# Two attention layers: pairs of heads in the linear attention, queries projected transposed, another order of the steps

### What does this kernel compute?

```python
# layer 0
xn = rmsnorm(x, norm_w)
q = (xn @ Wq).reshape(B, T_dec, H, hd)
k, v = (encoder_out @ Wkv) split into (B, T_enc, H, hd) each
q_phi, k_phi = taylor_feature_map(q @ Wqf), taylor_feature_map(k @ Wkf)
linear_out = einsum(q_phi, einsum(k_phi, v)) / (einsum(q_phi, k_phi.sum(axis=1)) + 1e-6)
k_win, v_win = (xn @ Wwin) split into (B, T_dec, H, hd) each
scores = where(allowed, q @ k_win^T / sqrt(hd), min)      # allowed: j <= i and j >= i - 64
x = x + concatenate([linear_out, softmax(scores) @ v_win]) @ Wout
# layer 1
q, k = rope(x @ Wq), rope(ctx @ Wk)                        # 16 heads of 64, even and odd channels turned
attn = softmax(where(mask, q @ k^T / 8, -1e9))
y = layernorm(x + (attn @ (ctx @ Wv)) @ Wo) * gamma + beta
```

### What was edited?

Three things change at once.

In layer 0 the linear scores of a pair of heads are one product over both tiles of a batch, by extra stacks qlin and klin that are read from the scratch with the second head in the upper partitions; the value product over these covers 256 columns. The 1e-6 is added by ScalarE's bias. The window's value products go by pairs of heads, and by halves of a tile (64 tokens) apart, with 64 columns each, so that their output has the layout of the linear one. Both then go through one bank, one reciprocal and one product on VectorE.

In layer 1 the projection makes the queries transposed, pair by pair of heads, 256 tokens wide. ScalarE copies the halves of the pair crosswise into qs, VectorE multiplies by the cosine, GpSimd by the sine and adds; no transposes remain. The channels of Wq and Wk are sorted on the host into even and odd ones.

The list ORDER is another one.

```diff
-    A.xT:0 C.q0:0 B.lin0:0 B.lin1:0 B.s0:0 B.s1:0 A.qk:0 B.d0:0 A.rest:0 A.enc:0 P.v0:1 B.d1:0 C.q1:0 P.v1:1
...
+    A.xT:0 B.s0:0 C.q0:0 B.d0:0 C.q1:0 A.qk:0 A.rest:0 A.enc:0 B.lin0:0 B.s1:0 B.lin1:0 B.s2:0 B.d1:0 A.mid:0
+    B.d2:0 A.lo:0 P.v0:1 A.load:0 C.q2:0 A.emid:0 B.t0:0 A.elo:0 A.vw:0 B.s3:0 C.q3:0 B.lin2:0 B.d3:0 B.t1:0
+    C.s0:0 B.t2:0 B.s0:1 C.d0:0 P.v1:1 C.e0:0 L.load:0 B.lin3:0 B.s1:1 B.t3:0 A.w0:0 B.d0:1 C.n0:0 C.s1:0
+    C.d1:0 B.d1:1 B.s2:1 C.e1:0 C.n1:0 B.lpv:0 B.d2:1 B.pv:0 B.t0:1 C.p0:0 C.s0:1 B.s3:1 C.d0:1 B.t1:1
+    C.e0:1 B.d3:1 P.v2:1 P.k0:0 C.p1:0 A.w1:0 C.s1:1 C.d1:1 B.t2:1 C.e1:1 C.n0:1 C.n1:1 B.t3:1 A.w2:0
+    B.o:0 B.norm:0 P.k1:0 C.y:0 B.pv:1 A.hi:0 C.p0:1 A.rd:0 B.cT:0 C.p1:1 B.o:1 B.norm:1 B.op:0 L.norm:1
+    C.fin:0 C.y:1 B.cT:1 K.kT:1 B.op:1 B.xT:0 P.v3:1 B.xT:1 K.vo:1 C.fin:1
...
@@ sync: the stacks are read @@
+                        for e in range(2):
+                            r = slice(64 * e, 64 * e + KR)
+                            of_e = lambda a: a.rearrange("r (k e) c -> e r k c", e=2)[e]
+                            sp.dma_start(qlin[p][r, :, :], of_e(qi)).then_inc(a_lin[p], 16)
+                            sp.dma_start(klin[p][r, :, S * e:S * e + S], of_e(ki)[:, :, T:T + S]).then_inc(a_lin[p], 16)
@@ tensor @@
-                        for k in range(4):
-                            for e in range(2):
-                                h = 2 * (4 * i + k) + e
-                                last = mm(r[64 * e:64 * e + 64, 128 * k:128 * k + 128], kst[p][0:KS, h, T:T + S],
-                                          qst[p][0:KS, h, j, :, :].rearrange("r e t -> r (e t)"), start=True, stop=True)
+                        for k in range(2):
+                            last = mm(r[:, T * k:T * k + T], klin[p][0:KS, 2 * i + k, :], qlin[p][0:KS, 2 * i + k, :],
+                                      start=True, stop=True)
...
-                        for h in range(H0):
-                            n, q = h // 4, slice(NVO * (h % 4), NVO * (h % 4) + NVO)
-                            last = mm(r[q, 128 * n:128 * n + 128], vw[p][:, j, h, :], pt[:, h, :], start=True, stop=True)
+                        for n, e, o in itertools.product(range(2), range(2), range(2)):
+                            for g in range(4):
+                                k = 4 * n + g
+                                at = ((2 * j + e) * PAIRS + k) * 3 * VC + VC * o
+                                last = mm(r[NVO * g:NVO * g + NVO, 128 * n + W * e:128 * n + W * e + W], vw[p][:, at:at + NVO],
+                                          pt[:, 2 * k + o, W * e:W * e + W], start=o == 0, stop=o == 1)
...
-                            last = mm(r[q, 128 * n:128 * n + 128], vbd[p][:, k, :], wt[:, k, :], start=True, stop=True)
+                            last = mm(r[q, T * n:T * n + T], vbd[p][:, k, :], wt[:, k, :], start=True, stop=True)
...
-                        for n in range(4):
-                            last = tr(r[:, 128 * n:128 * n + 128], oT[:, n, :], ident[:, :])
...
+                            tr(r[:, 128 * n:128 * n + 128], lT[:, n, j, :, :].rearrange("c e t -> c (e t)"), ident[:, :])
...
+                            last = tr(r[:, 256 + 128 * n:256 + 128 * n + 128], oT[:, n, :], ident[:, :])
...
-                        cols = slice(512 * i, 512 * i + 512)
-                        mm3(r, x1U[p][:, j, :], x1L[p][:, j, :], w1q_r[:, 0, cols], w1q_r[:, 1, cols]).then_inc(ring_filled[bank], 1)
-                    if name in ("C.t0", "C.t1"):
-                        i = int(name[-1])
-                        pe.wait_ge(c_qr, b.tile(2, j, i + 1))
-                        for k in range(4):
-                            last = tr(r[:, 128 * k:128 * k + 128], qa[:, i, 128 * k:128 * k + 128], ident[:, :])
+                        xU, xL = (a[p][:, :, :].rearrange("c j t -> c (j t)") for a in (x1U, x1L))
+                        for k in range(2):
+                            cols = slice(256 * n + 128 * k, 256 * n + 128 * k + 128)
+                            last = mm3(r[:, T * k:T * k + T], w1q_r[:, 0, cols], w1q_r[:, 1, cols], xU, xL)
...
@@ scalar @@
-                        cp(qT[:, i, :, :].rearrange("d k t -> d (k t)"), r).then_inc(ring_drained[bank], 1)
+                        wait(act, c_qr, b.at(4, n + 1) - 2)
+                        for e in range(2):
+                            last = cp(qs[64 * e:64 * e + 64, n % 2, :], r[64 - 64 * e:128 - 64 * e, :])
+                        last.then_inc(c_qs, 1)
...
@@ vector @@
-                        v.tensor_scalar(den[:, 0, :].rearrange("t (k e) -> t k e", e=2), lin[:, :, :, HD0], 1e-6, None, ALU.add)
...
-                        v.reciprocal(rden[:, :, :], den[:, :, :]).then_inc(b_den, 1)
...
+                        v.reciprocal(rden[:, :, :].rearrange("t a (k o) -> t (a k) o", o=2), heads[:, :, :, HD0]).then_inc(b_rden, 1)
...
+                        v.tensor_tensor(out=comb[:, :, :].rearrange("t a (k o d) -> t (a k) o d", o=2, d=HD0), in0=heads[:, :, :, 0:HD0],
+                                        in1=by.broadcast_to([128, 2 * PAIRS, 2, HD0]), op=ALU.mult).then_inc(ring_drained[bank], 1)
...
-                        wait(dve, c_qr, b.tile(2, j, i + 1) - 2)
-                        rope(qa[:, i, :], qb[:, i, :], r, cosq[:, j:j + 1, :], sinq[:, j:j + 1, :], 128, ring_drained[bank])
+                        cos = cosT[:, :].rearrange("d (a t) -> d a t", a=1).broadcast_to([128, 2, T])
+                        v.tensor_tensor(out=qT[:, 2 * n:2 * n + 2, :], in0=r.rearrange("d (k t) -> d k t", t=T), in1=cos,
+                                        op=ALU.mult).then_inc(ring_drained[bank], 1)
...
@@ gpsimd @@
-                        g.tensor_tensor(out=qa[:, i, :], in0=qa[:, i, :], in1=qb[:, i, :], op=ALU.add).then_inc(c_qr, 1)
+                        pool.wait_ge(c_qs, b.at(4, n + 1))
+                        g.tensor_tensor(out=part, in0=part, in1=sin, op=ALU.mult).then_inc(c_qp, 1)
                         drained(pool, ring_drained, st, name, j)
+                        pool.wait_ge(c_qp, b.at(4, n + 1))
+                        g.tensor_tensor(out=qT[:, 2 * n:2 * n + 2, :], in0=qT[:, 2 * n:2 * n + 2, :], in1=part, op=ALU.add).then_inc(c_qr, 1)
```

More of the change, by code:

```diff
@@ L48 @@
 KR = SLOTS * HD0
+VC = HD0 + 1
 KS = 112
@@ L172, in filled_before, with filled_last @@
         wait(eng, sems[bank], fill)
+def filled_last(eng, sems, st, name, j):
+    if st.last is not None and st.last.b is not None:
+        bank, fill = st.last.ring(name, j)
+        wait(eng, sems[bank], fill)
 def wait(eng, sem, value):
@@ L204, in build @@
         ident = sb("ident", [128, 128])
[L205 to L209, removed]
+        ident_b = sb("ident_b", [128, 128], BF16)
+        window = sb("window", [128, NJ, 1, 128], BF16)
+        cosT, sinT = sb("cosT", [128, T]), sb("sinT", [128, T])
+        sel = sb("sel", [128, 2])
         big3 = sb("big3", [3, 1])
@@ L239, in build @@
         qst = two("qst", [128, H0, NJ, 2, W], BF16)
-        kst = two("kst", [128, H0, T + S], BF16)
-        vw = two("vw", [128, NJ, H0, NVO])
+        kst = two("kst", [128, H0, T], BF16)
+        qlin, klin = two("qlin", [128, PAIRS, T], BF16), two("klin", [128, PAIRS, 2 * S], BF16)
+        vw = two("vw", [128, NJ * 2 * PAIRS * 3 * VC + NVO - 2 * VC])
         vbd = two("vbd", [128, PAIRS, NVO])
+        eps_col = sb("eps_col", [128, 1])
         mx = sb("mx", [128, H0])
         pw = sb("pw", [128, H0, 128])
-        wt = sb("wt", [128, PAIRS, 128])
+        wt = sb("wt", [128, PAIRS, T])
+        window_f = wt[:, 0, :].rearrange("t (j r) -> t j r", j=NJ)
+        blocks, bd, wkT = wt[:, 1, 0:128], wt[:, 1, 128:256], wt[:, 2, 0:128]
         pt = sb("pt", [128, H0, 128])
-        oT, lT = sb("oT", [128, 4, 128]), sb("lT", [128, 2, 128])
-        den, rden = sb("den", [128, 2, H0]), sb("rden", [128, 2, H0])
+        oT, lT = sb("oT", [128, 2, 128]), sb("lT", [128, 2, NJ, 2, W])
+        rden = sb("rden", [128, 2, H0])
         comb = sb("comb", [128, 2, D])
@@ L294, in build @@
         a_st = [sem(f"a_st{p}") for p in range(2)]
+        a_lin = [sem(f"a_lin{p}") for p in range(2)]
         k_mrow, k_cos, k_kr = sem("k_mrow"), sem("k_cos"), sem("k_kr")
@@ L522, in emit @@
                         if g == 0 and j == 0:
-                            pe.wait_ge(a_st[p], b.same(7 * 16, 7 * 16))
-                        mm(r, ident4[:, 0, :], window[:, j, :, :].rearrange("t h r -> t (h r)"), start=True, stop=False)
+                            pe.wait_ge(a_st[p], b.same(6 * 16, 6 * 16))
+                        mm(r, ident_b[:, :], window[:, j, :, :].broadcast_to([128, 4, 128]), start=True, stop=False)
                         for k in range(4):
@@ L559, in emit @@
                         last.then_inc(ring_filled[bank], 1)
                     if name == "B.o":
+                        if j == 0:
+                            drained(pe, ring_drained, st, "B.lpv", 0, own=bank)
```

(76 more changed lines are left out.)

141 lines of the change are left out of this document (63 added, 78 removed), and 2 rows, old and new, of the table RING.

### What does the profiler show before the change?

The page is one execution under the profiler, slowest core; times in us unless marked ns, Lnnn a source line. Parts: engine busy times, 40 slices in busy tenths (PEclk is TensorE's granted clock), DMA queues, the critical chain, the costliest instruction groups (busy, mean ns, idle before and its releaser), DMA issues.

```text
span 681.9 us, 16717 instructions
## 1 busy us (share of the span) xinstructions
PE 601.0 (88%) x6077; PEld 501.7 (74%) x6077; DVE 598.5 (88%) x1560; ACT 343.7 (50%) x713; POOL 244.9 (36%) x283
## 2 busy tenths in 40 slices
PE   1637899999999999999999999999999999999975
PEld 0525677886878777886878777886878777887854
DVE  6428898999989998999989998999989998999873
ACT  1214554654646554654646554654646554655532
POOL 7102133334243433334242433344242433344343
PEclk9999999999999999999999999999999999999998
DMA  4181726253635326253635326253635326251010
GB/s 131 52 173 46 125 67 105 70 82 84 102 81 91 62 70 105 74 78 83 103 79 92 62 70 106 74 77 84 102 83 85 66 64 111 60 81 40 6 37 8
DMA packets 126518, 54.05 MB, mean 79 GB/s; under 512 B 83046, under 2 KB 123238, under 8 KB 125670
## 3 DMA queue, kind: packets, MB, share of 16 engines
q1 hardware_dynamic: 126438, 52.99, 39.9%
HBM read 28.32 MB, written 16.25 MB: 65 GB/s over the span
## 4 chain that ended last, share of the span: by engine, by line
DVE 68%; PE 13%; issue 10%; SPq 3%; ACT 2%; POOL 2%; DMA 1%; DVEq 0%; POOLq 0%; ACTq 0%
DVE mx L852 10%; DVE pw L859 9%; DVE qb L777 6%; DVE mx L912 6%; DVE qa L771 5%; DVE pex L919 5%; DVE lsum L926 4%; PE ring L621 3%; DVE lo L817 2%; DVE comb L885 2%; PE ring L551 2%; DVE xs L796 1%; PE ring L613 1%; DVE rest L813 1%; DVE rden L876 1%
## 5 line engine op out<-in xcount | busy, mean ns | idle before, releaser
L994 POOL TENSOR_TENSOR qa<-qa,qb 128x512 f32<-128x512 f32 x64 | 81.4, 1277 | 163.8 <-DVE qb L777 163.8
L999 POOL TENSOR_TENSOR pex<-pex,rsum 128x512 f32<-128x512 f32 x64 | 66.2, 1045 | 144.4 <-DVE rsum L929 144.1
L709 ACT ACTIVATE pt<-ring 128x512 f32<-128x512 f32 x128 | 74.1, 602 | 36.3 <-PE ring L544 36.3
L852 DVE TENSOR_REDUCE mx<-ring 128x4 f32<-128x512 f32 x128 | 85.1, 675 | 3.1 <-PE ring L527 2.6
L859 DVE TENSOR_TENSOR pw<-ring,mx 128x512 f32<-128x512 f32 x128 | 86.5, 676 | 1.1
L544 PE MATMUL ring<-ident,pw 128*128 128x128 f32 x512 | 75.7, 274 | 0.2 <-DVE pw L859 0.2
L621 PE MATMUL ring<-vo,pT 128*128 128x128 f32 x512 | 65.1, 281 | 7.2 <-DVE kb L777 4.0
L621 PEld LDWEIGHTS ring<-vo,pT 128*128 128x128 f32 x512 | 61.5, 195 | 10.6 <-DVE kb L777 5.3
L606 PEld LDWEIGHTS ring<-kbd,qT 128*128 128x128 f32 x512 | 67.3, 192 | 2.0
L606 PE MATMUL ring<-kbd,qT 128*128 128x128 f32 x512 | 67.4, 275 | 0.0
L544 PEld LDWEIGHTS ring<-ident,pw 128*128 128x128 f32 x512 | 57.9, 141 | 2.1 <-DVE pex L919 1.5
(11 more groups left out here) (163 smaller groups left out, 1381.1 us busy)
## 6 DMA issues: line engine op xcount, KB each, us to landing
vo<-vpair SPq DMA_DIRECT2D x32, 256.0 KB, 3.5
kst<-stack SPq DMA_DIRECT2D x16, 480.0 KB, 7.0
qst<-stack SPq DMA_DIRECT2D x64, 96.0 KB, 4.2
kst<-stack SPq DMA_DIRECT2D x16, 288.0 KB, 4.8
stack<-hi SPq DMA_DIRECT2D x48, 80.0 KB, 2.1
stack<-hi SPq DMA_DIRECT2D x48, 64.0 KB, 2.0
stack<-mid SPq DMA_DIRECT2D x32, 80.0 KB, 2.1
xa<-in_x SPq DMA_DIRECT2D x16, 128.0 KB, 2.3
```

Of the source, the lines that this page charges most:

```text
L709: nc.scalar.activation(pt[:, 4 * g:4 * g + 4, :].rearrange("r h t -> r (h t)"), r, ACT.Exp, scale=float(HD0) ** -0.5).then_inc(ring_draine ...
L852: v.tensor_reduce(out=mx[:, 4 * g:4 * g + 4], in_=r.rearrange("t (h r) -> t h r", r=128), axis=AX.X, op=ALU.max).then_inc(b_max, 1)
L994: g.tensor_tensor(out=qa[:, i, :], in0=qa[:, i, :], in1=qb[:, i, :], op=ALU.add).then_inc(c_qr, 1)
L999: g.tensor_tensor(out=pex[:, i, :].rearrange("t (h s) -> t h s", s=S), in0=pex[:, i, :].rearrange("t (h s) -> t h s", s=S), in1=rs, op=ALU ...
```

### How fast was the old version?

| | us |
|---|---|
| time, median of 3 runs | 681.38 (681.19 to 682.7) |
| the profiled execution's own time | 683.75 |
| its span in the trace | 681.9 |
| TensorE busy, matmuls | 601.0 (88%) |
| VectorE busy | 598.5 (88%) |
| ScalarE busy | 343.7 (50%) |
| GpSimd busy | 244.9 (36%) |

### What was predicted before the run?

It took TensorE and VectorE to share the limit, with TensorE alone setting the pace after the change: 681 us less 16 of TensorE work less 17 of its idle time gives 648 us, 620 to 672 eight times in ten.

### Faster or slower?

Run time went down by 4.5%.

The changed kernel took 651.08 us (median of 4 runs, 647.16 to 655.18) beside 682.04 us of the kernel before (681.19 to 683.25): a ratio of 0.9545, interval 0.9478 to 0.9612, or 31 us less. The profiled execution took 647.16 us with a span of 645.3 us.

A forecast was written before the change was run, and what follows sets the result against it.

The forecast's parts named there:

- both engines share the limit before: Steady stretch, 300 to 444 us: TensorE busy 135.99 and VectorE 134.83 of 144 us, so a gain needs relief on both.
- VectorE loses over a tenth of its work, 64 us, and stops setting the pace: VectorE: 47.6 us of sine products go, normalisation falls from 29.6 to 13 us; 64 us off in all.
- TensorE then sets the time alone: Changed kernel: with VectorE relieved by 64 us, TensorE alone sets the pace.
- its work falls by 16 us: TensorE: 50 us of query and window-output transposes go, 18 us of value products and 16 us of projection come; net -16 us.
- The value passes, reckoned at +18: Window's value products on TensorE: 1024 more passes with half the columns, between nothing and 34.6 us more; 18 taken.
- the query projection, reckoned at +16: Query projection on TensorE: 384 passes of 256 columns instead of 192 of 512; bound 40 us more, 16 taken for overlap.
- half of TensorE's idle time closes, 17 us: TensorE idles 8 of every 144 us, some 32 us over 580 us of steady work; half closes with VectorE ahead, -17 us.
- ScalarE and GpSimd having room: ScalarE and GpSimd, about half busy in the steady stretch, get longer queues but have room for the moved work.

### Why was the prediction right in its sum and wrong in its terms?

The main cause of the 31 us is VectorE's relief, shown for about 13 us and argued for the rest: VectorE held the time before (68% of the chain of waits), and it lost 61 us of busy time (598.5 to 537.8). With its sine products alone taken off the kernel before, the time fell by 13.4 us; with three quarters of TensorE's query transposes alone taken off, by nothing. Some 20 us more came with layer 0's one normalisation and pairs of heads, where VectorE's part was not isolated. The forecast of 648 us, with its range of 620 to 672, met 651.08, but by luck in its sum. It reckoned by TensorE: 16 us less work and 17 us less idle time. In the traces TensorE's busy time fell by 47 us (601.0 to 554.2) and its idle time over the span rose by 10 (80.9 to 91.1), so two large errors cancelled.

**That both engines share the limit before, by their busy shares of 94%: wrong for TensorE.** With three quarters of the query transposes taken off TensorE alone, 20.8 us of its work, the kernel took 683.58 us, as before. With the sine products taken off VectorE alone it took 669.84, 13.4 us less, and with both 662.75. VectorE held the time, and the next limit stood about 13 us behind it; there TensorE's work counted, for 7 us. The Trainium skill, Perfetto Trace Analysis, section Identifying the Most-Contended Engine, says that TensorE's matmul busy share is no good measure of how close a kernel is to its roofline. The runs agree that the share does not show what holds the time: at 94% busy, 20.8 us less work on TensorE changed nothing.

**That VectorE loses over a tenth of its work, 64 us, and stops setting the pace: right, though the size agrees partly by chance.** It lost 61 us, and its share of the kernel's chain went from 68% to 13%. But the 47.6 us of sine products were 34.1 us of busy time where they alone were removed, and the sum left out 16.0 us of copies of the denominators (10.7 + 5.3) that went as well, and 8.0 us that the low bfloat16 part of layer 0's stacks gained (18.1 to 26.1). The transposed queries and the new order, with layer 0 as it was, took 670.78 us (12.5 less than before), near the 13.4 of the sine products alone. This does not show that the sine products made it: with GpSimd's sine product cut short that same kernel took 655.45, so the 12.5 us are a larger gain less what the queries' new way costs. The other 20 us came with layer 0's part. In the kernel without it TensorE waited 14.0 us for VectorE's sum ahead of a step's last transposes, with it 3.0 us, and VectorE had 34% of the chain without it and 13% with it. How the 20 us divide between VectorE's shorter work, fewer transposes and narrower products was not tried, and the new order was never run alone.

**That TensorE then sets the time alone, and its work falls by 16 us: wrong in size, and half right.** The fall was 47 us in busy time. The value passes, reckoned at +18, cost 34.83 us in place of 34.60 though twice as many, and the query projection, reckoned at +16, fell from 60.06 to 56.60 us: both cost by their columns here, not by their number. TensorE has 56% of the chain after, and from the second half of the scores to the end of a step the chain runs on it; before that it runs mostly on ScalarE, VectorE and GpSimd. There 256 transposes put back, most of them in that first part, left the time at 651.7 us, but the same run shortened the low part by 8.7 us, so some of their cost may be hidden. What TensorE's shorter work in the second part brought was not tried.

**That half of TensorE's idle time closes, 17 us, with ScalarE and GpSimd having room: wrong.** The idle share of the steady stretch went from 5.6% to 4.9% only. Over the whole span the idle time rose, most of it in three waits of the start (26.5 to 34.5 us in all). GpSimd, 55% busy in the steady stretch, held up the time by its place and not by its load: the queries go from the projection through ScalarE's copy, VectorE's cosine product and two operations of GpSimd for each block, 1.28 us each, before the scores can start, and TensorE waited 19.7 us there. Cutting one of the two short gave 631.0 us. About half of that came from a meeting of engines: VectorE's low-part step, two SBUF operands, started just behind GpSimd's sine product and took 1.77 us instead of 0.68, on the way of the third query block. Moved in the list, with no work removed, the kernel took 640.6 us. The Trainium skill, SBUF — State Buffer, section Who interferes with whom, says that a VectorE instruction with two SBUF inputs contends with a GpSimd instruction that reads SBUF, and that the second to issue blocks until the first is done. The 1.77 us against 0.68, with GpSimd's own 1.28 us unchanged, agree.

VectorE's side shows the same limit: 61 us less work against a span 37 us shorter leaves 24 us more idle time. Its idle time ahead of the layer-1 maxima rose from 2.1 to 12.2 us, ahead of the queries' cosine product from 1.8 to 9.7, and ahead of the normalisation from 2.5 (three steps then) to 9.3, together 25 us; smaller changes elsewhere cancel.

VectorE still counts in the changed kernel: 43 us of maxima put back cost 10 us, and the added work also kept the low part out of GpSimd's way, which by itself is worth 10.5 us.

### What carries over to other kernels?

A busy share near 95% on TensorE is no proof of a limit: see who has the chain of waits, and price an engine by adding or removing work on it alone. Look then at whether the added work also moved other steps, since a shift in time can hide its cost. When work moves from a full engine to one with room, follow the way that the data now takes, since an engine at half load sets the time if the next stage waits behind it. Look in the trace for instructions of unchanged code that got longer: they show where two engines meet, and a move in the order may end it.

### What did the runs show of the hardware?

- A VectorE step with two SBUF operands took 0.68 us alone and 1.75 to 1.81 us in 14 of its 16 executions, each begun just behind a GpSimd product of 1.28 us. Placed elsewhere its mean was 0.79 us.
- 2048 value passes of 64 columns took 34.83 us and 1024 of 128 columns 34.60 us; 384 projection passes of 256 columns took 56.60 us and 192 of 512 columns 60.06 us.
- The weight loads of those projection passes rose from 31.77 to 48.93 us, as their number doubled.
- With 256 transposes (39.6 us) more, TensorE was busy 141.05 us of 144 in place of 136.97, and the kernel took 651.7 us beside 651.08; the low part was 8.7 us shorter in that run.
